# State-space convolution of a decoder block: 64 products over 128 rows in place of 256 over 32, sums and tile states on TensorE, the D term in the output copy

## What was changed

- The 32 Toeplitz steps use 64 matmuls over 128 rows and 64 output columns, in place of 128 over 64 rows and 32 columns. VectorE copies two banks and ScalarE two, with nothing added.
- x goes by chunk through 16 matmuls with a spreading matrix, two accumulated for each output. From each of the four PSUM banks come four copies (one for each group), scaled by a 0/1 mask of the rows of that group: 16 copies of 128x512, 4 by VectorE, 12 by ScalarE. The result is block-shaped (XCB), and a product has 128 rows and 128 columns of data: 64 products in place of 256.
- Sums to the ends of the chunks are made whole by TensorE over 32, 64, 96 and 128 rows, so VectorE no longer carries them from chunk to chunk. The tile state is expanded over all 128 rows by TensorE, and the chunk parts are added there: 32 matmuls of 256 columns in place of 16 of 512.
- The D term is no longer on the diagonal: GpSimd multiplies x by D * freq_align (XD), the reward is added to XD by VectorE, and VectorE alone copies the output, adding XD. A copy needs all output banks. The four reward matmuls are gone.
- The rows of D and freq_align are loaded ahead of x by the queue of x. GpSimd's clearing of the head selection waits for a VectorE step, and its split of the weights waits for x plus beta.

```diff
...
+    def block(r, g):
+        return (XCB[:, :, g, NT * r:NT * r + NT], m.ps[:, XC_BANK + r, :].rearrange("p (t d) -> p d t", t=NT), in_group[:, g:g + 1])
...
+        sp.dma_start(rows3[:, 0:2, :], a["conv_rows"][D_ROW:FA_ROW + 1].partition_broadcast(P)).then_inc(dr_ld, 16)
         sp.dma_start(X[:, :, :], a["x"].rearrange("(t p) d -> p t d", p=P)).then_inc(x_ld, 16)
+        sp.dma_start(rows3[0:1, REWARD, :], a["conv_rows"][REWARD:REWARD + 1]).then_inc(dr_ld, 16)
...
+        gp.wait_ge(dr_ld, 32)
+        gp.tensor_tensor(dfa[:, :], rows3[:, D_ROW, :], rows3[:, FA_ROW, :], ALU.mult).then_inc(xd_rd, 1)
+        gp.wait_ge(x_ld, 16)
+        gp.wait_ge(xd_rd, 1)
+        gp.tensor_tensor(XD[:, :, :], X[:, :, :], dfa[:, :].unsqueeze(1).to_broadcast([P, NT, D]), ALU.mult).then_inc(xd_rd, 1)
...
+        gp.wait_ge(xb_rd, 1)
         for n, (high, low, raw) in enumerate((m.w, m.c)):
             gp.wait_ge(w_hi, n + 1)
             split_low(gp, high[:, :, :], low[:, :, :], raw[:, :, :]).then_inc(m.wsp, 2)
...
-        for g in range(QT):
-            act.dma_start(dg[C * g:C * g + C, :, :],
-                          a["conv_rows"][:, CD * g:CD * g + CD].partition_broadcast(C)).then_inc(dg_ld, 16)
...
+        for h in range(2):
+            half = slice(NS * h, NS * h + NS)
+            act.activation(window[half, 0:C, h], down_row[half, :], ACT.Exp, scale=z_col[half, 0:1]).then_inc(a_dn, 1)
+        for r in (3, 0, 1, 2):
+            rows = slice(0, C * r + C)
+            act.activation(prev[rows, r, :], z_row[rows, :], ACT.Exp, scale=to_end[rows, r:r + 1]).then_inc(a_dn, 1)
         act.activation(decay[:, :], column(OWN_LAG, 3), ACT.Exp, scale=z_col[:, 0:1]).then_inc(a_dn, 1)
-        act.activation(carried[:, :], up_row[:, 0:C], ACT.Exp, scale=z_col[:, 0:1]).then_inc(a_dn, 1)
-        for r in range(QT):
+        act.activation(up[:, :], up_row[:, :], ACT.Exp, scale=z_col[:, 0:1]).then_inc(a_dn, 1)
+        act.wait_ge(tz_mm, TZ_ACT[0] + 1)
+        act.activation(*toeplitz(TZ_ACT[0]), ACT.Copy).then_inc(tz_ca, 1)
+        act.wait_ge(v_dn, 4)
+        for r in range(1, QT):
             act.wait_ge(xc_mm, r + 1)
-            act.activation(XC[:, :, NT * r:NT * r + NT], m.ps[:, XC_BANK + r, :].rearrange("p (t d) -> p d t", t=NT),
-                           ACT.Copy).then_inc(xc_cp, 1)
-        act.wait_ge(sp_dn, 3)
-        tile_sums, states = CP[:, QT - 1], SR[:, 0]
+            for g in range(QT):
+                to, of, mine = block(r, g)
+                act.activation(to, of, ACT.Copy, scale=mine).then_inc(blk_a, 1)
+                if (r, g) == (1, 1):
+                    act.wait_ge(tz_mm, TZ_ACT[1] + 1)
+                    act.activation(*toeplitz(TZ_ACT[1]), ACT.Copy).then_inc(tz_ca, 1)
+        act.wait_ge(part_rd, 1)
...
-        v.tensor_reduce(same[:, :], m.ident[:, :].rearrange("p (g l) -> p l g", g=QT), AX_X, ALU.add).then_inc(v_dn, 1)
-        v.wait_ge(dg_ld, 16 * QT)
-        v.tensor_tensor(dfa[:, :], dg[:, D_ROW, :], dg[:, FA_ROW, :], ALU.mult).then_inc(v_dn, 1)
-        for o, col in ((0, FIRST), (1, SECOND)):
-            v.tensor_scalar(reward2[:, :, o], dg[:, REWARD, :], column(col), None, ALU.mult).then_inc(rw, 1)
-        v.wait_ge(v_dn, 5)
-        v.tensor_tensor(DD[:, :, :], same[:, :].unsqueeze(1).to_broadcast([P, CD, C]),
-                        dfa[:, :].unsqueeze(2).to_broadcast([P, CD, C]), ALU.mult).then_inc(v_dn, 1)
-        v.wait_ge(v_dn, 6)
-        per = C // BANKS
-        for n, bank in enumerate(TZ_BANKS):
-            v.wait_ge(tz_mm, min(n, 2) + 1)
-            ls = slice(per * bank, per * bank + per)
-            v.tensor_tensor(TZ[:, :, ls], m.ps[:, bank, :].rearrange("p (l d) -> p d l", l=per), DD[:, :, ls],
-                            ALU.add).then_inc(tz_cp, 1)
-
+        v.tensor_reduce(in_group[:, :].rearrange("p (h s) -> p h s", h=2), m.ident[:, :].rearrange("p (s j h) -> p h s j", s=2, h=2),
+                        AX_X, ALU.add).then_inc(v_dn, 1)
+        for bank in TZ_VECTOR:
+            v.wait_ge(tz_mm, bank + 1)
+            v.tensor_copy(*toeplitz(bank)).then_inc(tz_cv, 1)
+        v.wait_ge(xc_mm, 1)
+        v.wait_ge(v_dn, 4)
+        for g in range(QT):
+            to, of, mine = block(0, g)
+            v.tensor_scalar(to, of, mine, None, ALU.mult).then_inc(blk_v, 1)
+        v.wait_ge(part_mm, 1)
+        times_c(v, 3).then_inc(part_rd, 1)
+        v.wait_ge(part_mm, 2)
+        times_c(v, 0).then_inc(part_rd, 1)
+        v.wait_ge(part_rd, 1)
+        v.wait_ge(a_dn, 9)
...
-        def step(out, state, by, add):
-            return v.scalar_tensor_tensor(out.rearrange("p s d t -> p (s d t)"), state.rearrange("p s d t -> p (s d t)"),
-                                          by, add.rearrange("p s d t -> p (s d t)"), ALU.mult, ALU.add)
-        for r in range(2):
-            v.wait_ge(part_mm, r + 1)
-            times_c(v, r).then_inc(part_rd, 1)
-        v.wait_ge(a_dn, 10)
-        v.wait_ge(part_rd, 2)
-        step(CP[:, 1], CP[:, 0], whole[:, 0:1], CP[:, 1]).then_inc(sp_dn, 1)
-        for r in range(2, QT):
-            v.wait_ge(part_mm, r + 1)
-            times_c(v, r).then_inc(part_rd, 1)
-            v.wait_ge(part_rd, r + 1)
-            v.wait_ge(sp_dn, r - 1)
-            step(CP[:, r], CP[:, r - 1], whole[:, 0:1], CP[:, r]).then_inc(sp_dn, 1)
-        v.wait_ge(sp_dn, 3)
...
-        v.wait_ge(cs_rd, 2)
-        for r in range(1, QT):
-            step(SR[:, r], SR[:, 0], whole[:, r - 1:r], CP[:, r - 1]).then_inc(cs_rd, 1)
+        for n, r in enumerate((1, 2)):
+            v.wait_ge(part_mm, 3 + n)
+            times_c(v, r).then_inc(part_rd, 1)
+        v.wait_ge(dr_ld, 32)
+        v.wait_ge(xd_rd, 2)
+        for o, col in ((0, FIRST), (1, SECOND)):
+            v.scalar_tensor_tensor(XD[0:1, o, :], rows3[0:1, REWARD, :], params[0:1, col:col + 1], XD[0:1, o, :], ALU.mult,
+                                   ALU.add).then_inc(xd_rd, 1)
...
+        v.wait_ge(xd_rd, 4)
+        v.wait_ge(y_mm, 1)
+        for g in range(BANKS):
+            tiles = slice(GT * g, GT * g + GT)
+            v.tensor_tensor(Y[:, tiles, :].rearrange("p t (g c d) -> p t g c d", g=QT, c=BANKS),
+                            m.ps[:, Y_BANK:Y_BANK + BANKS, :].rearrange("p c (d g t) -> p t g c d", d=DB, g=QT)[:, tiles],
+                            XD[:, tiles, :].rearrange("p t (g c d) -> p t g c d", g=QT, c=BANKS), ALU.add).then_inc(y_ad, 1)
...
-        for i in range(C):
-            for g in range(QT):
-                h = g // 2
-                l = (i + C // BANKS * h) % C
-                half, first = slice(NS * h, NS * h + NS), CD * (l % (C // BANKS))
-                mm = nc.tensor.matmul(m.ps[C * g:C * g + C, l // (C // BANKS), first:first + CD],
-                                      window[half, C - 1 - l:2 * C - 1 - l], cta[half, CD * (g % 2):CD * (g % 2) + CD],
-                                      start=True, stop=True, tile_position=(NS * h, C * g))
-            if i in (15, 23, 31):
-                mm.then_inc(tz_mm, 1)
...
+        def powers(bank):
+            for l in range(C // BANKS * bank, C // BANKS * (bank + 1)):
+                for s in range(2):
+                    first = CD * (l % (C // BANKS))
+                    mm = nc.tensor.matmul(m.ps[2 * C * s:2 * C * s + 2 * C, TZ_BANK + bank, first:first + CD],
+                                          window[:, C - 1 - l:2 * C - 1 - l, :].rearrange("p j h -> p (j h)"), cta[:, CD * s:CD * s + CD],
+                                          start=True, stop=True, tile_position=(0, 2 * C * s))
+            mm.then_inc(tz_mm, 1)
+        for bank in range(3):
+            powers(bank)
 
         pe.wait_ge(x_ld, 16)
+        pe.wait_ge(io, 6)
         for r in range(QT):
-            for g in range(QT):
-                rows = slice(C * r, C * r + C)
-                mm = nc.tensor.matmul(m.ps[C * g:C * g + C, XC_BANK + r, :], m.ident[rows, rows],
-                                      X[rows, :, CD * g:CD * g + CD], start=True, stop=True, tile_position=(C * r, C * g))
+            for h in range(2):
+                for s in range(2):
+                    rows, g = slice(C * r, C * r + C), 2 * h + s
+                    mm = nc.tensor.matmul(m.ps[2 * C * s:2 * C * s + 2 * C, XC_BANK + r, :], spread[rows, r, 1 - h:1 - h + 2 * C],
+                                          X[rows, :, CD * g:CD * g + CD], start=(h == 0), stop=(h == 1),
+                                          tile_position=(C * r, 2 * C * s))
             mm.then_inc(xc_mm, 1)
-
-        def part_sums(first):
-
-            for h, tg in ((0, 0), (1, 1), (0, 1), (1, 0)):
-                for r in range(first, first + 2):
-                    rows = slice(C * r, C * r + C)
-                    mm = nc.tensor.matmul(m.ps[NS * h:NS * h + NS, P_BANK[r] + tg, :], prev[rows, :],
+        powers(3)
+
+        def sums(r):
+
+            rows = slice(0, C * r + C)
+            for tg in range(2):
```

(147 more changed lines are left out.)

43 lines of the change are left out of this document (14 added, 29 removed).

## The program it belongs to

```python
powers = jnp.exp(k_idx[:, None] * (delta[0] * A)[None, :])       # A = -exp(A_log), 64 states
K = jnp.einsum('ln,dn->ld', powers, C)                           # a causal filter for each of 256 channels
y = causal convolution of u (1024 x 256) with K, along the sequence
y = y + u * D
y = y * freq_align, and reward added to the first row            # what the FFT, the scaling and the inverse come to
y = layernorm(y) * gamma + beta
x = layernorm(x + y)
```

## Baseline

| | |
|---|---|
| time, median of 3 (range) | 294.2 us (293.61 to 294.96) |
| the profiled execution's own time, its span | 294.03 us, 292.3 us |
| spans of the 8 cores | 289.1 to 292.3 us |
| busy, PE / DVE / ACT / POOL | 84% / 63% / 47% / 25% |
| chain that ended last, the convolution's products (line 575) | 9.4% of the first 75 us of it |
| granted TensorE clock, 22 to 34 us | 0.50 to 0.51 |
| granted TensorE clock, 36 to 42 us | 1.00 |
| TensorE busy, 22 to 34 us | 5.55 us of 12 |

### One profiled run, no edit

How to read it: one execution, slowest core, us unless ns; L and a number is a source line. 1 busy time by engine, 2 the same in 40 slices (tenths; PEclk the granted TensorE clock), 3 DMA queues, 4 the chain that set the end, 5 groups by cost and what they waited for, 6 DMA issues and landing times.

```text
span 292.3 us, 5573 instructions; the slowest of 8 cores (289.1 to 292.3 us)
## 1 busy us (share of the span) xinstructions
PE 246.0 (84%) x2196; PEld 153.8 (53%) x2196; DVE 184.8 (63%) x433; ACT 138.3 (47%) x239; POOL 73.1 (25%) x110
## 2 busy tenths in 40 slices
PE   6663768848888888899989989897999997999980
PEld 6533436635554522333433423265878885888870
DVE  1749969943378676876987999974448952020135
ACT  5201254395542436559988578655672111110121
POOL 8900091023000061112112123100561441043220
PEclk9975596987999869999999999999999999999997
DMA  6222008007342147638327339800000000000002
GB/s 168 88 89 63 4 9 41 0 19 175 123 84 87 61 145 128 137 106 240 122 81 229 125 87 305 258 3 3 2 4 0 2 0 6 0 2 0 0 0 72
DMA packets 13606, 22.44 MB, mean 77 GB/s; under 512 B 3463, under 2 KB 9767, under 8 KB 13575
## 3 DMA queue, kind: packets, MB, share of 16 engines
q10 hardware_dynamic: 4672, 11.78, 13.6%
q1 hardware_dynamic: 7815, 10.01, 13.0%
q0 software_dynamic: 1088, 0.22, 1.7%
HBM read 18.94 MB, written 3.13 MB: 75 GB/s over the span
## 4 chain that ended last, share of the span: by engine, by line
PE 63%; DVE 14%; ACT 10%; issue 8%; DMA 2%; ACTq 1%; DVEq 0%
PE psum L1669 20%; PE psum L1302 7%; PE psum L1244 6%; PE psum L1285 6%; PE psum L1724 5%; ACT probabilities L1115 3%; PE psum L807 3%; PE psum L851 3%; PE psum L575 2%; DMA d_fa_reward_by_group<-in_conv_rows 2%; PE psum L1760 2%; DVE x L1165 2%; PE psum L819 2%; DVE ln_stats L479 2%; PE psum L586 1%
## 5 line engine op out<-in xcount | busy, mean ns | idle before, releaser
L1115 ACT ACTIVATE probabilities<-psum 128x1024 f32<-128x1024 f32 (+3 forms) x72 | 51.0, 742 | 24.2 <-PE psum L1285 23.7
L1165 DVE CUSTOM_DVE_ANT_0 x<-psum,causal_mask 128x410 bf16<-128x410 f32 x64 | 39.8, 634 | 15.7 <-PE psum L1244 15.7
L1244 PE MATMUL psum<-k_rows_early,q_rows 100*128 100x154 bf16 (+2 forms) x128 | 31.3, 305 | 3.3 <-DVE max_partial L1165 1.3
L1168 DVE TENSOR_REDUCE max_partial<-psum 128x1 f32<-128x512 f32 (+1 forms) x48 | 29.7, 619 | 6.5 <-PE psum L1244 6.0
L1054 POOL TENSOR_SCALAR_AFFINE_SELECT probabilities<-probabilities 128x256 f32<-128x256 f32 x32 | 14.0, 439 | 67.3 <-ACT probabilities L1115 67.2
L123 POOL TENSOR_TENSOR gated_low<-gated_raw,gated_high 128x512 fp32r<-128x512 f32 x14 | 18.1, 1291 | 45.6 <-DVE gated_high L1626 25.0
L1302 PE MATMUL psum<-probabilities,v_rows 128*32 128x512 f32 (+3 forms) x288 | 28.1, 461 | 0.2
L1669 PE MATMUL psum<-gelu_low,h_T_rounded 128*128 128x512 f32 x64 | 25.0, 391 | 1.5 <-ACT gelu_raw L1517 1.5
L1669 PE MATMUL psum<-gated_low,h_T_rounded 128*128 128x512 f32 x64 | 25.2, 393 | 0.1
L1669 PE MATMUL psum<-gelu_high,h_T_rounded 128*128 128x512 f32 x64 | 25.0, 390 | 0.0
L1669 PE MATMUL psum<-gated_high,h_T_rounded 128*128 128x512 f32 x64 | 24.9, 390 | 0.0
(11 more groups left out here) (236 smaller groups left out, 505.5 us busy)
## 6 DMA issues: line engine op xcount, KB each, us to landing
h_T_raw<-in_h_T ACTq DMA_DIRECT2D x16, 512.0 KB, 5.0
w_T_raw<-in_w_T ACTq DMA_DIRECT2D x6, 512.0 KB, 5.6
k_scratch<-parts SPq DMA_DIRECT2D x4, 384.0 KB, 3.2
x<-in_x SPq DMA_DIRECT2D x1, 1024.0 KB, 7.8
q_scratch<-parts SPq DMA_DIRECT2D x2, 384.0 KB, 7.0
k_rows_early<-k_scratch SPq DMA_DIRECT2D x3, 252.0 KB
q_rows<-q_scratch SPq DMA_DIRECT2D x3, 192.0 KB
k_rows_late<-k_scratch SPq DMA_DIRECT2D x3, 192.0 KB
```

Source lines behind the costliest of these rows:

```text
L1115: act.activation(PR[:, gs % RPS, pr, :, off:512], m.ps[:, b0:b0 + 2, off:512], ACT.Exp).then_inc(e_dn, 1)
L1165: v.tensor_tensor_reduce(masked[k % 2][:, 0:width], bank, m.mask[:, mask:mask + width], 1.0, LOWEST, ALU.add, ALU.max, mxp[:, h, tiles, c] ...
L1168: v.tensor_reduce(mxp[:, h, tiles, c], bank.rearrange("p (a b) -> p a b", a=number), AX_X, ALU.max).then_inc(red, 1)
L1244: mm = nc.tensor.matmul(m.ps[:, bank, col:col + kn], Q[0:MASKED, HG * n + h, P * i:P * i + P], keys(m, MASKED, HG * n + h, k0, kn), start= ...
```

## Timing with the edit

New time over old: 0.9897, so faster.

The kernel became faster by 1%, about half of what was forecast. Over 20 runs each, the kernel before took 295.81 us in the median (293.61 to 297.89) and the changed one 293.02 us (290.58 to 295.92); the ratio is 0.9897 with a 95% interval of 0.987 to 0.9923. The 294.2 us known at the time of the prediction was a median of 3 runs, so 1.6 us of the 4.4 us between 288.6 and 293.02 are the base and not the change. In some runs the cores of one die show a lower clock and take some per cent longer; ratios and the medians of the experiments leave such runs out, and mean spans are those of cores with a mean granted clock above 0.90.

What follows compares the result with a forecast made beforehand. The convolution was taken as bound until 41.5 us by a chain across engines, its widest piece the 256 small products. Output would end near 35.7 instead of 41.49; the 5.6 us gain carried through gives 288.6 us, range 286.3 to 292.5.

Steps and rivals of the forecast that it cites:

- the last group of sums ahead of the products: Convolution, between ScalarE's last copy, ending near 21 us, and the first product at 22.6 us; priced at 1.6 us.
- Products, 13.5 to 4.0 us.: Convolution's small products on TensorE: 7.1 us busy plus 6.5 without instructions would become 3.5 us plus 0.5 for one gap.
- The allowance of 0.5 us for one gap: Among the 64 products: 0.5 us for one stretch without instructions, on top of 3.5 us at full clock.
- What stands ahead: products at 22.6 us.: Convolution up to the first product: no shorter than before; products would start at 22.6 us and end at 26.6.
- x was put at 10 us: Input load at the start of the convolution: x, which landed at 9.09 us before, would land at 10.
- the spreading was put at about 4: Matmuls spreading x by chunk, ahead of the copies: about 4 us instead of 1.14, first bank ready after 1.7.
- ScalarE's 12 copies hold back the products.: Ahead of the products: 12 masked copies and a Toeplitz copy at 0.52 us each, with a wait between, ending near 21.
- Behind the products: 9.1 us in place of 7.1.: Products' end to output copied: expansion 5.1 us, adding S1 1.2 to 1.5, output copies 2.6; the reward's 0.3 goes.
- The expansion: Behind the products on TensorE: 32 matmuls, fewer running side by side, would take 5.1 us where it took 4.21.
- the output copy: End of the convolution: VectorE's four copies take 2.6 us, where the last copy ended 1.3 us after TensorE.
- The fear of strict pairs at half clock (14 us): Strongest slower case: expansion takes 14 us, not 5, and GpSimd's D term delays its other work; some 297 us; slower 0.05.
- "The gain should reach the end.": Layer norm and everything after: they follow the output copy, so the gain of 5.6 us should reach the kernel's end.

## Afterwards

### Why the prediction was right in its direction and too large

The main cause of the gain is the number of TensorE instructions of the products. In the kernel before, 256 products made 1,024 instructions, and TensorE stood three times without instructions among them, 256 instructions apart, for 1.53 to 3.33 us each; so they took 13.2 us from the start of the first to the start of the last in the mean of the cores. As 64 products they are 256 instructions and took 4.2 us without a gap. With each of the 64 made twice the products took 3.8 us more and the convolution ended 4.0 us later, so this stretch lies wholly on the path. Of the 9.0 us gained, 3.6 were lost ahead of the products and 1.3 behind them; 4.1 us reached the layer norm, and 2.5 the end of a core in the profiled runs (about 2.7 in the mean spans of all runs).

Two steps of the prediction failed: the last group of sums ahead of the products, priced at 1.6 us, took 3.3 us in the mean, and the gain at the layer norm did not all reach the end.

- **Products, 13.5 to 4.0 us.** Right: 13.4 to 4.5 in the mean, from the start of the first to the end of the last. The allowance of 0.5 us for one gap was not used by a gap; half clock on the first of them took its place.
- **What stands ahead: products at 22.6 us.** Too early; they came at 24.0 in the mean, 25.0 on the profiled core. The failed term is the last group of sums over 96 rows, 1.6 us between the end of the copies (21) and the products. It took 2.7 to 3.7 us on the eight cores, 3.3 in the mean. The clock doubled it: on the cores of later runs where the clock stayed at 1.00 the same group took 1.9 us, and 3.7 where it was 0.50 throughout. The terms ahead of it came out together: x was put at 10 us and landed at 10.9, the spreading was put at about 4 and took 2.0 to 2.6, and the copies ended at 20.8.
- **x as the first load.** x landed at 8.9 in the kernel before; in the changed one the rows of D and freq_align, copied to all partitions, go ahead of it. With x loaded first it landed at 8.6 and the products came 1.4 us sooner. This is 1.4 us that the change gave away.
- **ScalarE's 12 copies hold back the products.** The prediction named ScalarE as what ends last, and the chain of waits shows just that, but it was half the story. With the copies shared 8 and 8 with VectorE they ended 1.8 us sooner and the products came only 0.4 us sooner: TensorE had waited for the copies 0.8 to 1.2 us only, and stood busy with its own sums, about 9.4 us on core 2 in place of 3.5 before. The prediction priced none of the sums but the last group. Twelve of these 16 matmuls took 5.6 us at full clock, where 16 over 32 rows had taken 3.5 mostly at half clock. That sums over more rows leave fewer tiles of the array to run side by side is my reading of the code; no run changed the rows alone.
- **Behind the products: 9.1 us in place of 7.1.** A little too dear: 8.5 in place of 7.2 in the mean, from the end of the last product. The expansion took 4.5 us where 5.1 was estimated, and the output copy 2.5 where 2.6 was. The fear of strict pairs at half clock (14 us) did not come true; the clock was 1.00 there.
- **"The gain should reach the end."** This step failed too. It held to the end of attention (4.0 of 4.1 us). But the FFN took 0.9 us longer in the mean from its first gated to its last gelu activation, with its own code unchanged. TensorE's program was shorter by 976 records, and a pause for code of 0.7 to 1.0 us now fell inside the first FFN layer, at the same instruction in all 8 cores. With 66 instructions more ahead of it the pause was gone (43.3 us for the stretch in place of 44.1), and the kernel before got the pause when it was given 50 more (43.9 to 44.4 in place of 43.2, on seven cores). With each product made twice, 256 instructions more, it stood at the same instruction again. The Trainium skill, "Runtime: NRT & Kernel Launch", section "Instruction fetch mechanics", adds that a branch breaks the sequential supply of code. It fits that the pause stands 23 records behind a branch, but no run here moved the branch. Another 0.6 us was lost behind the last gelu activation, to the dips of the clock told below.
- **The books.** By its own terms the prediction has the output copied 5.8 us sooner (35.7 in place of 41.49). In the mean of the cores it was 4.1. The 1.7 us between them are made up so: 1.7 more for the last sums, 0.5 more for the products, 0.3 less since the copies ended sooner, 0.6 less for what stands behind the products, and 0.4 since the mean of the cores before was 41.1 and not 41.5. The FFN and what follows took 1.5 us more. Against the forecast time, 1.6 us are the base, 294.2 in place of 295.81. With x first and the 66 instructions together the mean span of a core was 5.6 us below that of the kernel before in the same set of runs, so a gain of the size that was forecast was there to be had, part of it by an order of the loads that the forecast had not reckoned with.

What stays open: half clock and pauses for code stood together in the products of the kernel before. TensorE was busy 5.6 us of the 12 from 22 to 34 us on core 6, at 0.50; if the pauses had stayed the same at full clock, some 2.8 us would have gone at most (my estimate), and no run set the two apart. Then, three of the 8 cores of the changed kernel's profiled run had a granted clock of 0.5 for 3.4 us behind the second hidden layer of the FFN. From the last gelu activation to the end they took 48.2 to 48.3 us, the others 46.3 to 46.8. Here is TensorE on core 0, which has the dip (window, length, busy and records, clock, DMA share, GB/s):

```profile
240.00:247.00 7.00, 5.13 (x23) 1.00 0.01 4
247.00:252.00 5.00, 5.00 (x16) 0.66 0.02 3
```

It comes right behind TensorE's wait between two layers, 1.8 to 1.9 us on these three cores. Over the profiled runs of the changed kernel and its variants, without the cores at a low clock, 7 of 40 cores had it, and none of 16 in the two of the kernel before; the wait was 1.5 to 1.9 us there, and a core with 2.0 had no dip. It raises the slowest core, and with it the time. What decides it was not tested. Nor was it tested what a lower or higher clock in attention did, where dips between 85 and 116 us differ from core to core in both kernels.

### What to carry to other kernels

Count instructions, and not columns alone, where matmuls are small: in a long row of 32x32 products 256 TensorE instructions cost 3.46 us or more here, though they ran in 1.93, so packing four small products into one over all rows paid even though it added 12 masked copies and longer sums. When a change shortens an engine's program, look at the stages behind it as well: pauses for code move, and a stage that nobody touched can lose a microsecond; mean spans over all cores show it where the slowest core does not. A term that TensorE runs just behind a wait is best priced at both levels of the clock: 1.9 or 3.7 us here for the same sums. And before something is loaded ahead of the input that everything waits for, ask who needs it first.

### What the runs showed of the hardware that was not expected

A burst of 256 TensorE instructions ran in 1.93 us at half clock and was followed by 1.53 us or more without any, at the same instructions on all 8 cores, and a 16 KB packet of kind "instruction" went with each; 256 instructions that took 4.1 us had no pause behind them, nor had 512 in a row (8.14 us). It is no fixed price: 256 instructions of the Toeplitz steps, ahead of the first such pause of the kernel before, ran in 1.84 us on five of its cores. A pause of 0.7 to 1.1 us in straight-line code came and went with 50 or 66 instructions put some 150 us ahead of it. And the sums, 16 matmuls over 32 rows that before ran in 3.5 us mostly at half clock, took 9.3 us on core 2 when they spanned 32 to 128 rows, with the columns unchanged, and the first 5.6 of these were at full clock.
